# Windowed attention and MLP on one core: the square of f moved from ScalarE to VectorE

### What does this kernel compute?

```python
a = _shifted_window_attention(x, qkv_w, qkv_b, proj_w, proj_b, logit_scale, cpb_w1, cpb_b1, cpb_w2)
x = x + _layernorm(a, norm1_g, norm1_b)
h = jax.nn.gelu(x @ fc1_w.T + fc1_b, approximate=False) @ fc2_w.T + fc2_b
x = x + _layernorm(h, norm2_g, norm2_b)
return x
```

### What was edited?

ScalarE no longer squares f. VectorE does it, by a product of the copy of f with itself, right behind its own copy in the same iteration; it waits for its own copy and for the fold that frees the buffer of squares. The buffers, the semaphores and all other work stay as they are.

```diff
@@ mlp_act
-            s = t - 1
-            if 0 <= s < STEPS:
-                wait(eng, "f_copied", s + 1)
-                wait(eng, "fold_done", s - 1)
-                nc.scalar.activation(m_sq[:, s % 2, :], m_f[:, s % F_RING, :], ACT.Square).then_inc(S["msq_ready"], 1)
             m = group_due(t)
             if m is not None:
                 nc.scalar.preload_act_table_set("natural_log_exp_and_others")
@@ mlp_dve
                 wait(eng, "f_ready", s + 1)
                 nc.vector.tensor_scalar(m_f[:, s % F_RING, :], f_bank, fc2_b[:, 0:1], None, ALU.add
                                         ).then_inc(S["f_copied"], 1)
+                wait(eng, "f_copied", s + 1)
+                wait(eng, "fold_done", s - 1)
+                f = m_f[:, s % F_RING, :]
+                nc.vector.tensor_tensor(m_sq[:, s % 2, :], f, f, ALU.mult).then_inc(S["msq_ready"], 1)
             s = t - MLP_LAG
```

### What did one profiled run look like?

How to read it: one execution, slowest core, us unless ns; L and a number is a source line. 1 busy time by engine, 2 the same in 40 slices (tenths; PEclk the granted TensorE clock), 3 DMA queues, 4 the chain that set the end, 5 groups by cost and what they waited for, 6 DMA issues and landing times.

```text
span 1070.0 us, 29727 instructions
## 1 busy us (share of the span) xinstructions
PE 951.6 (89%) x11164; PEld 494.4 (46%) x11164; DVE 838.6 (78%) x1707; ACT 721.8 (67%) x1073; POOL 837.4 (78%) x1033
## 2 busy tenths in 40 slices
PE   2799999999999999999999999999975998998960
PEld 2455555555555555555555555555541332232310
DVE  1599999999999999999999999999981256665655
ACT  0566766676667666766676667666733999999960
POOL 4589999999999999999999999999972046555656
PEclk9999999999999999999999999999995999999975
DMA  6112222222222222222222222222213368788855
GB/s 47 50 45 64 83 62 63 65 84 61 63 67 76 67 63 68 81 62 64 67 75 67 65 65 83 61 64 65 65 41 98 97 174 240 239 246 245 241 175 187
DMA packets 80529, 104.16 MB, mean 97 GB/s; under 512 B 33764, under 2 KB 35204, under 8 KB 80388
## 3 DMA queue, kind: packets, MB, share of 16 engines
q1 hardware_dynamic: 62420, 85.37, 28.6%
q0 software_dynamic: 17584, 16.90, 5.9%
q10 hardware_dynamic: 384, 0.00, 0.1%
HBM read 51.04 MB, written 34.28 MB: 80 GB/s over the span
## 4 chain that ended last, share of the span: by engine, by line
PE 54%; ACT 16%; issue 11%; DVE 11%; DMA 5%; POOL 1%; SPq 1%; DVEq 0%; POOLq 0%; ACTq 0%
PE bank L274 14%; PE bank L339 6%; PE bank L331 6%; PE bank L294 6%; PE bank L317 6%; PE bank L324 5%; ACT placed L633 5%; DVE PT L407 4%; ACT r_a L394 4%; DVE smax L456 4%; ACT r_a L396 4%; PE bank L603 4%; DMA placed<-root_scratch 4%; PE bank L612 2%; PE bank L289 1%
## 5 line engine op out<-in xcount | busy, mean ns | idle before, releaser
L541 POOL TENSOR_SCALAR placed<-kn,const_sb 128x512 f32<-128x512 f32 x512 | 344.2, 694 | 23.6 <-DVE kn L498 23.6
L274 PE MATMUL bank<-placed,PT 128*32 128x144 f32 x4096 | 152.9, 290 | 21.5 <-DVE PT L407 6.0
L274 PEld LDWEIGHTS bank<-placed,PT 128*32 128x32 f32 x4096 | 116.6, 110 | 85.8 <-issue 59.1
L680 POOL TENSOR_TENSOR m_y<-placed,m_x 128x512 f32<-128x512 f32 x64 | 81.4, 1272 | 93.6 <-DVE placed L659 93.5
L633 ACT ACTIVATE placed<-bank,fc_b 128x1024 f32<-128x1024 f32 x128 | 136.4, 1128 | 13.8 <-PE bank L603 13.6
L294 PEld LDWEIGHTS bank<-placed,qm 128*32 128x32 f32 x4096 | 104.0, 109 | 80.1 <-issue 80.1
L294 PE MATMUL bank<-placed,qm 128*32 128x128 f32 x4096 | 138.4, 276 | 0.0
L555 POOL TENSOR_TENSOR x<-ln_z,xT 128x512 f32<-128x512 f32 x64 | 130.2, 2034 | 5.3
L519 POOL TENSOR_TENSOR o_sum<-OT 128x256 f32<-128x256 f32 x128 | 93.9, 734 | 39.9 <-DVE OT L439 39.8
L603 PE MATMUL bank<-m_x,w 32*128 32x512 f32 x512 | 104.6, 708 | 20.8 <-ACT placed L633 10.8
L653 DVE TENSOR_SCALAR placed<-bank,fc_b 128x512 f32<-128x512 f32 x64 | 47.6, 743 | 82.2 <-PE bank L612 81.9
(11 more groups left out here) (109 smaller groups left out, 1775.8 us busy)
## 6 DMA issues: line engine op xcount, KB each, us to landing
X<-x SPq DMA_DIRECT2D x64, 256.0 KB, 2.8
placed<-v_sb SPq DMA_DIRECT2D x512, 32.0 KB, 2.0
x_scratch<-x SPq DMA_DIRECT2D x64, 256.0 KB, 2.3
m_x<-x_scratch SPq DMA_DIRECT2D x64, 256.0 KB, 5.5
placed<-root_scratch POOLq DMA_DIRECT2D x64, 256.0 KB, 6.7
y<-Y SPq DMA_DIRECT2D x64, 256.0 KB, 5.2
root_scratch<-root SPq DMA_DIRECT2D x11, 64.0 KB
const_sb<-constants SPq DMA_DIRECT2D x1, 639.5 KB
```

The costliest lines, as they stand in the source:

```text
L274: mm = nc.tensor.matmul(bank[32 * g:32 * g + 32, 6 + n // 2, (n % 2) * VW:(n % 2 + 1) * VW], PT[:, st * 128 + g * 32:st * 128 + g * 32 + 3 ...
L541: last = nc.gpsimd.tensor_scalar(kblk[:, v % 2, :, j * N:(j + 1) * N], kn[:, v % 2, :].rearrange("p (w m) -> p w m", m=N), cst["c_mask_row ...
```

### What were the times without the change?

| what | before |
| --- | --- |
| median of 3 runs | 1077.26 us (1073.68 to 1077.75) |
| the profiled execution's own time | 1071.88 us |
| its span | 1070.0 us |
| TensorE (PE) busy | 951.6 us, 89% |
| VectorE (DVE) busy | 838.6 us, 78% |
| GpSimd (POOL) busy | 837.4 us, 78% |
| ScalarE (ACT) busy | 721.8 us, 67% |

### What was expected?

ScalarE bounds the MLP at 3.35 us per step; VectorE, DMA and the roots' ring then hold about 3.05. Saving 16 us over 53 steps plus 2 us in the first steps gives 1077 - 18 = 1059 us, range 1049 to 1070.

### Did it help?

Faster: a run takes 1.1% less time than it did.

| | before | after |
| --- | --- | --- |
| median | 1075.47 us (4 runs, 1071.8 to 1077.75) | 1062.3 us (4 runs, 1060.25 to 1067.62) |
| ratio after to before | | 0.9888, 95% interval 0.984 to 0.9937 |
| the profiled execution's own time | 1071.88 us | 1061.98 us |
| its span | 1070.0 us | 1060.1 us |
| VectorE busy | 838.6 us | 884.3 us |

The changed kernel is faster by 1.1%, 13 us by the medians. The profiled execution of the kernel before was one of its quickest, so the two spans differ by 9.9 us only; what is read from the two traces has to add up to that.

The account below looks back on a forecast made before the run.

Parts of the forecast that it names:

- The sign and its cause: In the MLP stage ScalarE sets the pace; giving up its squares makes the kernel faster by over 0.5%, chance 0.86.
- a floor of 3.05 us per step: MLP step time expected after the change, down from 3.35 us, held just above VectorE, DMA and the roots' buffers.
- three limits: In the MLP: VectorE's step 2.9 us, DMA engines no step under 2.9 us, roots' three buffers 2.8 us per step.
- The length of the pass: VectorE's added 128x512 square in each MLP step, estimated at 0.70 us from other passes of 706 to 758 ns.
- ScalarE's relief: Six squares of 0.646 us leave each MLP group, 3.9 us; ScalarE alone would fall from 3.35 to about 2.7 us per step.
- the 16: Saving forecast in us over the MLP: 0.3 us in each of 53 steps.
- the drain: The last twelve steps of the MLP, forecast to keep their time.
- VectorE's four passes: VectorE's work per MLP step with the square added: 0.74 + 0.70 + 0.76 + 0.71 = 2.9 us.
- The DMA engines: Busy 0.86 of an MLP group at 3.35 us per step, which allows no step under 2.9 us.
- The ring of three for the roots: MLP roots' buffers: load 6.3 us, VectorE's product 0.75, GpSimd's sum 1.27; 8.3 us for three steps, 2.8 per step.
- TensorE's stall at the table loads: TensorE's stall around the two table loads in an MLP group, forecast to stay; TensorE busy 17.53 of 20.08 us.
- the strongest way to the other side: MLP squares held some 0.8 us by GpSimd's sum: VectorE 3.7 us per step, about 1096 us; chance of slower 0.06.

### Why was the prediction right, and which of its steps were not?

The forecast was 1059 us with 1049 to 1070, as a gain; measured were 1062.3 us, a ratio of 0.9888 (0.984 to 0.9937). The sign and its cause were right. The size came within the range by a floor of 3.05 us per step, made up from three limits of which none alone held the kernel there, so the nearness of the number is in part luck.

**Main cause, shown.** ScalarE paced the MLP before the change, and the gain is what it gave up. With the square on no engine at all the kernel took 1062.42 us, the time of the changed kernel; with ScalarE's square kept and VectorE making a second one it took 1079.74 us against 1077.28 us. So taking the square from ScalarE brings the 1.1 to 1.4%, and the pass on VectorE costs about 0.2% (0.0 to 0.4), and nothing that could be told from the scatter once ScalarE is relieved. The length of the pass was as forecast, 0.70 us, and measured 0.696 us. In a group of six steps ScalarE's busy time fell from 18.7 us to 15.86 us, and its waits for TensorE's first product rose from 3.6 to 26.3 us in the stage of the MLP, which is what an engine looks like that no longer sets the pace. ScalarE was not quite alone before: a group at a granted TensorE clock of 1.00 took 18.79 us with ScalarE busy 18.64 us, but one at 0.84 took 21.07 us with ScalarE busy 18.75 us. With the square ScalarE also lost its wait for VectorE's copy of f (3.3 us between 870 and 1010 us before); no run separates that from the square's own work.

**ScalarE's relief: right in kind, too large in size.** The prediction took six squares of 0.646 us, 3.9 us, off each group. ScalarE's busy time fell by 2.9 us. The records of the square overlap those of the gelus on either side: in a steady stretch of before, gelu pairs that last 2.12 us start every 2.52 us, so the square cost about 0.4 us of pace.

**The pace reached: too optimistic by half in the traces.** Forecast were 3.35 to 3.05 us per step; the groups show 3.32 to 3.16, which is 8.4 us over nine groups in place of the 16. Of these 2.9 us fell in the first group, which uses next to no roots yet (19.82 to 16.96 us), and 5.6 us in the other eight, 0.12 us per step in place of 0.3. Part of that goes with TensorE's granted clock, whose mean over the eight was 0.92 before and 0.96 after: at 1.00 the one group of before took 18.79 us, and the five of after took 18.25 to 19.39 us. Over the whole span the clock was 0.955 to 0.970 in the eight executions without a square on ScalarE (made on VectorE, or on no engine), and 0.944 to 0.959 in 23 with it (thirteen of the kernel before, ten with the second square on VectorE). So the clock rose with the relief of ScalarE; how much of the gain is its part no run separates. A further 1.0 us came ahead of the groups and 0.5 us behind them, both small beside what single traces differ by (842.6 to 845.0 us ahead of the groups, with the same work there); the drain kept its time, as forecast. The medians are 13 us apart because the profiled execution of before was a quick one.

**The three limits that were to stand at 2.8 to 2.9 us per step: none of them alone held the pace.** VectorE's four passes were to bound the step at 2.9 us; with the square made on no engine, and so one pass fewer, the time was 1062.42 us, the same. The DMA engines, up to 0.96 busy in a group, were to allow no step under 2.9 us; with a quarter of the output stored their share fell from 0.88 to 0.74, and the kernel took 1059.32 us. The ring of three for the roots was to turn in 8.3 us; in the chain of waits it took 9.76 us, with a load of 7.7 us in place of 6.3 (the median load rose from 6.8 to 7.3 us). But with a fourth buffer the waits for the roots went from 14.5 us to 0.0, the transposes waited 17.8 us for their stores in place of it, and the time was 1061.4 us.

**What the prediction left out as a term: TensorE's clock.** It named only TensorE's stall at the table loads and took it as fixed. Where no roots and stores interfere, TensorE is the next limit behind ScalarE: in the first group the second products of the changed kernel start 2.3 us apart, with TensorE's products following each other without a wait, while ScalarE waits about 0.2 us per step, and the group takes 16.96 us at a granted clock of 1.00, 1.1 us over ScalarE's busy time. The same work took 19.95 us at 0.83, when the products behind the 1.2 us wait at the table load came at the lower of the two levels, 1.2 GHz (1.94 us in place of 1.06 for the second product). This 3 us is as much as ScalarE's whole relief per group. It can also take back what another relief brings: with TensorE's second product halved the first group took 18.78 us at 0.82. The Trainium skill, page "TensorE: Matmul & The Clock Gate", section "What's actually happening", says that the array's clock is gated by how busy it has been, with the throttled level as the default; the trace agrees as far as the lower level appears behind waits of TensorE, and it shows that the same wait does not always bring it.

**The collision that was the strongest way to the other side: real, and rare.** If each square had been held by GpSimd's sum, the kernel would have been slower. Of the 64 squares the median took 692 ns, and one was lengthened, to 921 ns; it started inside a sum:

```profile
859.88 1.27 POOL L679 TENSOR_TENSOR m_y<-placed,m_x 128x512 f32<-128x512 f32 x1 [8.61 <-DVE placed L658]
859.99 0.75 DVE L648 TENSOR_SCALAR placed<-bank,fc_b 128x512 f32<-128x512 f32 x1 [0.19 <-PE bank L612]
860.78 0.92 DVE L653 TENSOR_TENSOR placed<-placed 128x512 f32<-128x512 f32 x1
```

The sum ended at 861.15, the square 0.55 us later. In VectorE's order the transpose and the copy of f stand between the product that starts the sum and the square, and 0.71 + 0.71 us of them cover the sum's 1.27 us. The square that met a sum is that of the iteration with the first product, where VectorE has no transpose yet. VectorE's products of f with the roots met sums too, in the drain, where copy and square are gone: their median was 750 ns, the longest took 1.25 us after the change and 1.36 us before it. The Trainium skill, page "SBUF — State Buffer", section "SBUF: two separate sides", says that VectorE with two SBUF inputs and GpSimd exclude each other on a shared port pair for a whole instruction. By that the square would end its 0.69 us behind the sum; it ended 0.55 us behind it, so the trace agrees in the delay and is 0.14 us short of the whole.

**What stays open.** What holds the groups with roots at 18.3 to 19.4 us even at a granted clock of 1.00, 2.4 us and more over ScalarE's busy time, is not settled. It is no single one of VectorE's passes, the buffers of roots, the output traffic or TensorE's second product; each was taken away or cut alone without a gain beyond the scatter, the last of these in a trace at a lower clock. With a fourth buffer for the roots, a quarter of the output stored and half of the second product left out together the kernel took 1048.29 us, but of the 12.9 us of span only 3.9 us were in the groups, no more than single traces differ by, and they still took 18.5 us on average. That leaves the order in which TensorE, VectorE and ScalarE hand over to each other (TensorE waits for VectorE's copy of f to free its bank, ScalarE for TensorE), together with the lower clock seen behind such waits. TensorE's wait for that copy was 2.3 us before the change and 19.9 us after it, 12.9 us with the square on no engine, and still 16.4 us with the three relieved together. This is argued from the waits and not shown; a second bank for f, or products that keep TensorE busy during the table loads, were not tried.

### What carries over to other kernels?

Test a move of work in two halves, removal alone and addition alone: here two runs showed that the gain is that of the removal. What a relieved engine gives back is its rise in pace (2.9 us per group), not the sum of the durations (3.9), and it is capped by whatever stands next, which may be another engine's clock. A long wait in the chain is no proof of a limit: a fourth buffer made it vanish, and another wait took its place at the same time.

### What did the runs show of the hardware that was not expected?

The same products behind the same wait of 1.2 us ran at either granted level in different executions. The first group, where TensorE and ScalarE have the same work in all of these kernels, took 16.96 us at a granted clock of 1.00 in the changed kernel and 16.97 us at 1.00 with half of each row stored, 18.54 us at 0.91 with a fourth buffer for the roots, 19.95 us at 0.83 with a quarter of the output stored, and 20.09 us at 0.83 with the square on no engine.

With half of TensorE's second product left out the clock over the whole span was 0.948 to 0.956 in four executions, against 0.958 to 0.970 in four of the changed kernel, and the times were 1060.45 and 1062.3 us. Less work of TensorE went with a lower clock and did not give a shorter time; that the one caused the other is not shown.
